# The batch loop of a fused adaLN transformer block: from a hardware loop to straight code

## What was changed

In the programs of SyncE, TensorE, ScalarE, GpSimd and VectorE the hardware loop over the batches becomes a Python loop, so that the body is written seven times into each program, with `b` a number. Nothing else is changed.

```diff
-            with sp.Fori(0, B - 1) as b:
+            for b in range(B - 1):
                 batch(b, True)
...
-            with pe_.Fori(0, B - 1) as b:
+            for b in range(B - 1):
                 first_slot("loop", b)
...
-            with act.Fori(0, B - 1) as b:
+            for b in range(B - 1):
                 first_slot("loop", b)
...
-            with gp.Fori(0, B - 1) as b:
+            for b in range(B - 1):
                 first_slot("loop", b)
...
-            with dve.Fori(0, B - 1) as b:
+            for b in range(B - 1):
                 mod_copy(b, mod_c, 2, modc_ok)
                 first_slot("loop", b)
                 for s in range(2, NT):
                     slot("loop", b, s)
                 turn("loop", b)
```

## The computation

```python
mod = (silu(c) @ wmod).reshape(8, 6, 1, 512)
sa, ca, ga, sb, cb, gb = (mod[:, i] for i in range(6))
h = layernorm(x) * (1 + ca) + sa
q, k, v = rope(h @ Wq), rope(h @ Wk), h @ Wv
g = softmax(h @ Wg + bg)
# ck, cv: weighted sums of each 16 keys and values; two of the blocks are chosen for a batch
out = g0 * attn(q, ck, cv) + g1 * attn(q, chosen k, chosen v) + g2 * attn(q, k, v, window 128)
x = x + ga * (out @ Wo + bo)
h = layernorm(x) * (1 + cb) + sb
x = x + gb * (h @ base_W.T + base_b + low_rank(h) + top2_experts(h))
```

## The kernel as it stood

| what | value |
|---|---|
| time, median of 3 runs (lowest to highest) | 2412.96 us (2412.62 to 2415.22) |
| the profiled execution: time; span | 2411.82 us; 2410.0 us |
| busy: PE, PEld, DVE, ACT, POOL | 89%, 59%, 72%, 56%, 33% |
| granted TensorE clock, mean | 0.96 of full speed |
| the two instruction queues: packets, MB | 163, 2.67 and 137, 1.11 |
| data moved in all, mean rate | 90.31 MB, 37 GB/s |

### Profiler output for the unedited kernel

The page is one execution under the profiler, slowest core; times in us unless marked ns, Lnnn a source line. Parts: engine busy times, 40 slices in busy tenths (PEclk is TensorE's granted clock), DMA queues, the critical chain, the costliest instruction groups (busy, mean ns, idle before and its releaser), DMA issues.

```text
span 2410.0 us, 54681 instructions
## 1 busy us (share of the span) xinstructions
PE 2140.0 (89%) x17944; PEld 1414.2 (59%) x17944; DVE 1744.8 (72%) x4740; ACT 1338.7 (56%) x4701; POOL 787.2 (33%) x780
## 2 busy tenths in 40 slices
PE   3888999899997999979999799989999799997887
PEld 0665666466664666646666466646666466664454
DVE  3456888668885788757887588866888578875775
ACT  1234666556665566636656466645666546664564
POOL 0333333243333233333332333323333333333121
PEclk9998999999999999989999899998999999998989
DMA  6010000200011000110001100020001100011000
GB/s 230 18 40 14 24 28 23 75 15 28 28 36 58 28 23 28 45 50 19 28 28 41 54 23 28 23 74 16 28 28 36 59 24 27 28 45 40 23 19 18
DMA packets 48956, 90.31 MB, mean 37 GB/s; under 512 B 6761, under 2 KB 6761, under 8 KB 48657
## 3 DMA queue, kind: packets, MB, share of 16 engines
q1 hardware_dynamic: 39440, 69.74, 9.6%
q10 hardware_dynamic: 9216, 16.78, 1.9%
HBM read 69.68 MB, written 16.83 MB: 36 GB/s over the span
## 4 chain that ended last, share of the span: by engine, by line
issue 59%; POOL 25%; PE 8%; DVE 3%; ACT 2%; DMA 1%; POOLq 1%; SPq 0%; DVEq 0%; ACTq 0%
POOL csp L1291 5%; POOL css L1283 4%; POOL ra L1323 3%; POOL ra L1275 3%; POOL xc L1318 3%; POOL kr L1275 2%; POOL wbt_s L1305 1%; POOL wo_s L1299 1%; POOL vec L1271 1%; POOL h_lo L1311 1%; ACT pw L1033 1%; PE ps_m L506 1%; PE ps_m L508 1%; PE ps_m L507 1%; DMA wa_s<-wa_in 1%
## 5 line engine op out<-in xcount | busy, mean ns | idle before, releaser
L1033 ACT ACTIVATE pw<-ps_s,wmax 128x128 f32<-128x128 f32 x1024 | 359.3, 380 | 161.8 <-DVE wmax L1553 161.6
L506 PE MATMUL ps_m<-w_hi,h_hi 128*128 128x512 f32 x768 | 372.6, 485 | 35.2 <-DVE rbf L1520 19.0
L1043 ACT ACTIVATE pw<-pw,wden 128x128 f32<-128x128 f32 x1024 | 313.0, 401 | 5.0 <-DVE wden L1563 4.8
L507 PE MATMUL ps_m<-w_lo,h_hi 128*128 128x512 f32 x768 | 307.7, 401 | 0.0
L508 PE MATMUL ps_m<-w_hi,h_lo 128*128 128x512 f32 x768 | 307.4, 400 | 0.0
L1067 ACT ACTIVATE pT<-ps_s 80x512 f32<-80x512 f32 (+7 forms) x240 | 141.8, 591 | 258.5 <-PE ps_o L634 156.2
L702 PE MATMUL ps_m<-wbt_s,h2T 128*128 128x512 f32 x512 | 253.9, 615 | 0.0
L1311 POOL TENSOR_TENSOR h_lo<-hT,h_hi 128x512 fp32r<-128x512 f32 x57 | 72.3, 1269 | 545.8 <-ACT h_hi L993 545.8
L667 PE MATMUL ps_m<-wo_s,aT 128*128 128x512 f32 x512 | 246.4, 606 | 0.0
L597 PE MATMUL ps_s<-kT,qT 32*128 32x256 f32 (+1 forms) x2048 | 150.4, 410 | 91.2 <-ACT pw L1033 81.7
L1574 DVE COPY_PREDICATED pT<-keep_prev,ps_t 128x512 f32<-128x512 uint32 x224 | 164.5, 734 | 92.3 <-PE ps_t L610 86.3
(11 more groups left out here) (187 smaller groups left out, 4315.4 us busy)
## 6 DMA issues: line engine op xcount, KB each, us to landing
xa<-x_in SPq DMA_DIRECT2D x65, 256.0 KB, 2.7
xc<-x_in SPq DMA_DIRECT2D x64, 256.0 KB, 2.7
out<-t ACTq DMA_DIRECT2D x64, 256.0 KB, 2.0
wo_s<-wo_in SPq DMA_DIRECT2D x8, 1024.0 KB, 6.6
wbt_s<-wbt_in SPq DMA_DIRECT2D x8, 1024.0 KB
gbc<-gate_rows SPq DMA_DIRECT2D x24, 256.0 KB, 5.1
pw<-wmod_in SPq DMA_DIRECT2D x3, 1024.0 KB, 5.8
pT<-wmod_in SPq DMA_DIRECT2D x3, 1024.0 KB, 5.2
```

The lines of the kernel that those rows point to most:

```text
L506: pe_.matmul(ps[:], h_hi[:, c, :], w_hi[:, col, c, :], start=(c == 0), stop=False)
L507: pe_.matmul(ps[:], h_hi[:, c, :], w_lo[:, col, c, :], start=False, stop=False)
L1033: ins = act.activation(pw[:, hw, :], ps_w[:, j, i, 1, :], ACT.Exp, bias=wmax[:, hw:hw + 1], accum_out=wden[:, 0, hw:hw + 1])
L1043: act.activation(pw[:, hw, :], pw[:, hw, :], ACT.Copy, scale=wden[:, 2, hw:hw + 1]).then_inc(wn_ok, 1)
```

## On the chip

| | before | after |
|---|---|---|
| time, median of 4 runs (lowest to highest) | 2412.79 us (2407.19 to 2415.22) | 2373.89 us (2372.63 to 2378.46) |
| profiled span | 2410.0 us | 2373.1 us |
| one iteration, mean of six (from one copy of `mod_a` to the next) | 286.53 us | 279.95 us |
| instructions recorded | 54681 | 48974 |
| the two instruction queues | 2.67 + 1.11 MB | 2.36 + 0.75 MB |

What follows compares the result with a forecast made beforehand. The prediction took engines standing still together at the loop's six returns as the bound. Six times 6.05 us gave 36.3 us, and 2413.0 - 36.3 = 2376.7 us, forecast as 2377 us, range 2364 to 2391 us.

Steps and rivals of the forecast that it cites:

- the idle time of VectorE and ScalarE at the start of an iteration is the return: Between loop iterations, DVE's 39.5 us before `mod_a`'s successor `mod_c` and ACT's 73.3 us before `hT` come from six branches back.
- it lies on the path: Before the next window scores PE idles 10.31 us after a return, 5.83 us after the passage out of the loop.
- The size of one return, 6.05 us: From `mod_a`'s copy to next window scores: 12.20 us with a return, 6.15 us at the exit; six give 36.3 us.
- The return that was read: The one return timed for the forecast, from `mod_a`'s copy at 753.93 to the next window scores at 766.13, 12.20 us.
- ScalarE's longer idle time is no further gain: ACT's 73.3 us before `hT` adds no gain, since most of it passes before DVE has finished the iteration.
- a part might be given back at the start of a batch, by the scaling of the weights or their loads: At a batch's start, GpSimd's weight scaling or the weight loads may end last and return part of the gain; not priced.
- the registers may give a little more: In the loops, the registers that count batches may add a little gain when removed; not priced.
- The other side, straight code that keeps the engines waiting for instructions: Straight code waits at ten places, not six returns: 4 x 6.6 = 26 us more, about 2439 us; chance of slower 0.03.

## Looking back

### Why the prediction was right, and what it left unpriced

The main cause of the 38.9 us (2412.79 to 2373.89 us) is the fetch of code at the six branches back, with its wait behind data loads in the DMA engines. While it ran, VectorE and ScalarE had nothing to execute, and TensorE waited for their results. With loops, registers and branches all kept, and the branches only announced at the head of the body, the kernel took 2384.26 us: 29.3 of the 39.7 us (against the 2413.59 us of the kernel before in that comparison) came back with no line of the work changed. The six waits of VectorE for nothing that the profile shows, 39.5 us in all, were gone in it.

- **That the idle time of VectorE and ScalarE at the start of an iteration is the return, and that it lies on the path: right.** With VectorE's loop alone kept and the other four engines in straight code the kernel took 2408.59 us: 34.7 us of the loss are there again. The Trainium skill, "Runtime: NRT & Kernel Launch", section "Instruction fetch mechanics", states this mechanism: a taken branch to code outside the two pages that the engine holds makes it wait for a fetch by DMA. The trace agrees: TensorE's branch took 3330 ns in the median, and 357 ns once it was announced, and VectorE went on 1.8 to 2.8 us after two packets of an instruction queue had started.
- **The size of one return, 6.05 us, the difference between one return and the one exit from the copy of `mod_a` to the next window scores: too high.** The six returns took 11.33 to 12.24 us, 11.85 us in the mean, and each passage without one 6.16 us: 5.69 us, so 34.1 us for six and not 36.3 us. The return that was read was one of the longer ones. Nor did all of it reach the end of the iteration: with the branches announced the six passages were 34.3 us shorter and the six iterations 29.9 us (286.53 to 281.55 us each). Whether the other 4.4 us are caught up after a return or are the price of announcing it, no run tells.
- **That ScalarE's longer idle time is no further gain: right, but not for the reason given.** It idled 73.3 us against VectorE's 39.5 us, but its loop alone cost 23.6 us, and beside VectorE's it cost 0.1 us (2408.67 against 2408.59 us, times known to within some 2.5 us). The prediction held that most of the 73.3 us passes before VectorE has finished the iteration; it is 33.7 us, less than half (5.6 of 12.55 us at the return that was read). The other 39.6 us are no gain because ScalarE reaches its branch 0.2 us after VectorE does, and the two stand side by side.
- **That a part might be given back at the start of a batch, by the scaling of the weights or their loads: a small part was, and its cause is open.** In the iteration after that return, VectorE was ahead of the old kernel by 6.1 us at its first window operation, by 5.2 to 5.5 us at its first two layer norms and by 7.2 us at the last. About 0.9 us is given back in the first slot, and more than that is won later. With the two weight loads cut short the straight kernel took 2372.09 us, within the scatter of the 2373.89 us, so the loads do not hold it up; the scaling was not varied.
- **That the registers may give a little more: something did, and it was left out of the sum; that it is the registers is not shown.** The six iterations gained 39.5 us in the trace where the passages gained 34.1 us: 5.4 us, 0.9 us an iteration, came outside the passages. It is not the clock, whose granted mean outside the passages is 0.98 in every iteration before and after. The kernel with announced branches has the passage of the straight one and still 1.6 us more in each iteration, 9.6 us in all, of which the instruction that announces the branch may be a part; it falls behind steadily, by 0.45 us after the first tile and 1.73 us after the eighth. TensorE's sequencer alone ran rows like the one below in the kernel before, and none in the straight one. That the register arithmetic costs the time is only argued: no run took it away alone.

```profile
L500 PEldq ALU_OP  x161: 32/32/32, 194.7 to 2161.0; - x161
```

- **The other side, straight code that keeps the engines waiting for instructions: did not come.** In the kernel after no wait of this kind stands before the first operations of a batch, and all six passages agree within 0.01 us. The code fetched even fell, from 3.78 to 3.11 MB.

So the forecast of 2377 us, 3 us above the measured time, has the mechanism right, and its closeness is in part luck: a term of the sum that was at least 2.2 us too large stands against one of 5.4 us in the iterations that had no price (39.5 - 34.1). In the profiled executions, 36.9 us apart, 1.2 us more came ahead of the first return, and the epilogue, 3.8 us longer at a lower granted clock, took that back and more.

Nearly half of what a return costs is not the fetch but what it queues behind. The loads of the feed-forward weights, 1 MB and 226 KB, are issued 1 us before VectorE's branch. With most of their columns left out and the loops kept the time was 2396.56 us, and the passage was 9.24 us: 3.1 us above straight code, where full loads make it 5.7 us. The first packet of code on queue 14 came 1.5 us after VectorE's branch in place of 4.1 to 4.4 us. So 2.6 us of a return are these two loads. The other 3.1 us are the fetch and what it still queues behind, since three transfers of 256 KB each are issued at the same place in both kernels. TensorE's branch, run before any of them is issued, took 3.3 us in the kernel before, with the DMA engines busy for 0.02 of it. That the fetches of several engines delay each other is small: VectorE waited 37.7 us with its loop alone, 39.5 us when all engines returned.

### What to carry to other kernels

A wait put down to "issue" at the first operation of a loop's body, once for each return, points to the branch; compare the passage with the loop's exit in the same trace to see how much of it is on the path. If the body is long, write it out, or announce the branch if the program would grow too large (here that kept three quarters of the gain), and in either case look at what loads are issued just before the branch. Since the engines' waits lie side by side, the loop of one engine left in place can cost most of the gain: VectorE's alone cost 34.7 of 39.7 us, ScalarE's 23.6 us.

### What the runs showed of the hardware

- A return to code that must be fetched held TensorE's branch for 3.3 us while the DMA engines were busy for 0.02 of the time. VectorE, whose branch itself takes 73 ns, stood for 6.6 us behind it (up to 7.0 us) with 1.25 MB of weight loads just issued, and for 4.0 us with most of these left out; on the path that was 5.7 and 3.1 us.
- A fetch of code queues behind data: its packets took 0.3 to 0.4 us each behind the full loads, no longer than behind the short ones, but started 4.1 to 4.4 us after VectorE's branch in place of 1.5 us.
- An announced branch took that wait away on TensorE (3330 to 357 ns in the median), VectorE and ScalarE. At the exit ScalarE waited once, and its first exponential came 3.15 us later than in straight code.
- The same epilogue took 221.48 us at a mean granted clock of 0.89 and 227.08 us at 0.86; the clock moves between 1.2 and 2.4 GHz, and in the longer one it was at 1.2 GHz for more of the time (62 against 48 us). PE's busy time in it went from 172.76 to 179.33 us.
